# Row numbers by DMA instead of a copy, and 32 of 1024 rows per visit fetched by one-row DMAs, in a four-layer graph network

## The diff under test

The row numbers stay in HBM: SyncE sends each visit's 8 columns to the ring by a DMA (`load_slots`, in all four phases), and GpSimd waits for that DMA, with no copy and no read of the visit's pair. In both scatter sums the last indirect DMA fetches 96 rows instead of 128. SyncE and ScalarE fetch 16 of the other 32 each: a DMA brings 16 row numbers into SBUF, the engine waits for it, loads them into registers, and issues 16 one-row DMAs (`fetch_strays`). TensorE waits for these too. The loops of visits, of the node phases and of the last phase are aligned to a fetch block, and the back edge of VectorE's attention loop has a prefetch hint.

```diff
-    def serve(self, sp, users, turn=None):
+    def serve(self, sp, users, turn):
...
-        with eng.Fori(0, groups - 1) as g:
+        with in_one_block(self.nc, eng, groups - 1, hinted) as g:
...
-def gather_rows(vis, pool, table, width, slots, rows, copied, landed, free):
+def load_slots(vis, sp, slots, slotted, seen, visit):
+
+
+    i, r, v = visit
+    tile, _ = vis.pair(sp, i)
+    seen.wait(sp, v - R)
+    sp.nop(nofuse=True)
+    sp.dma_start(slots[:, r * G:(r + 1) * G], vis.srcs[:, ds(tile, G)]).then_inc(slotted[r], 16)
+    return tile
+
+
+def gather_rows(vis, pool, table, width, slots, rows, slotted, landed, free, last=P):
 
     g = vis.nc.gpsimd
-    copied.start(pool)
 
     def turn(visit):
         i, r, v = visit
-        tile, _ = vis.pair(pool, i)
 
         for used in free:
             used.wait(pool, v - R)
-        g.tensor_copy(slots[:, r * G:(r + 1) * G], vis.srci[:, ds(tile, G)]).then_inc(copied.sem, 1)
-        copied.wait(pool, v)
+        pool.wait_ge(slotted[r], (v - r) * (16 // R) + 16)
 
         g.nop(nofuse=True)
         for t in range(G):
-            g.indirect_dma_start(rows[:, r, t, 0:width], None, table,
-                                 bass.IndirectOffsetOnAxis(slots[:, r * G + t:r * G + t + 1], 0)).then_inc(landed[r], 16)
+            n = last if t == G - 1 else P
+            g.indirect_dma_start(rows[0:n, r, t, 0:width], None, table,
+                                 bass.IndirectOffsetOnAxis(slots[0:n, r * G + t:r * G + t + 1], 0)).then_inc(landed[r], 16)
 
     vis.loop(pool, turn)
 
 
+def fetch_strays(vis, eng, listed, strays, first, table, rows, heard, strayed, used, visit):
+
+    i, r, v = visit
+    tile, _ = vis.pair(eng, i)
+    used.wait(eng, v - R)
+    eng.nop(nofuse=True)
+    eng.dma_start(strays[:], listed[ds(tile + (G - 1), 1), first:first + STRAYS]).then_inc(heard, 16)
+    eng.wait_ge(heard, v * 16 + 16)
+    eng.nop(nofuse=True)
+    if (eng, "strays") not in vis.regs:
+        vis.regs[eng, "strays"] = [eng.alloc_register(f"stray{k}_{vis.nc.next_id()}") for k in range(STRAYS)]
+    numbers = vis.regs[eng, "strays"]
+    eng.load(numbers, strays[:])
+    for k in range(STRAYS):
+        row = eng.snap(numbers[k], min_val=0, max_val=NP - 1)
+        eng.dma_start(rows[first + k:first + k + 1, r, G - 1, :], table[ds(row, 1), :]).then_inc(strayed[r], 16)
...
 def wait_landed(eng, landed, r, v):
...
+def in_one_block(nc, eng, count, hinted=False):
+
+    return nc.Fori(0, count, engines=(eng.engine,), hint_back_edge=hinted, head_slot={eng.engine: 0})
...
-                vis.serve(sp, 4)
+                vis.serve(sp, 4, lambda visit: load_slots(vis, sp, slots, slotted, ev["z_"], visit))
...
-                vis.loop(dve, turn, 4)
+                vis.loop(dve, turn, 4, hinted=True)
...
+        strays = [sb(f"strays{k}", [1, STRAYS], I32) for k in range(2)]
+        strayed = [sem(f"strayed{r}") for r in range(R)]
+        heard = [sem("heard0"), sem("heard1")]
+        first = [P - 2 * STRAYS, P - STRAYS]
...
-                vis.serve(sp, 3)
+
+                def turn(visit):
+                    load_slots(vis, sp, slots, slotted, ev["agg"], visit)
+                    fetch_strays(vis, sp, listed, strays[0], first[0], table, rows, heard[0], strayed, ev["agg"], visit)
+
+                vis.serve(sp, 4, turn)
+
+            @block.scalar
+            def _(act):
+                vis.loop(act, lambda visit: fetch_strays(vis, act, listed, strays[1], first[1], table, rows, heard[1], strayed,
+                                                         ev["agg"], visit))
 
             @block.gpsimd
             def _(pool):
-                gather_rows(vis, pool, table, D, slots, rows, ev["copied"], landed, [ev["agg"]])
+                gather_rows(vis, pool, table, D, slots, rows, slotted, landed, [ev["agg"]], first[0])
...
                     wait_landed(pe, landed, r, v)
+                    pe.wait_ge(strayed[r], (v - r) * (32 * STRAYS // R) + 32 * STRAYS)
...
-                    tile, node = vis.pair(sp, i)
+                    tile = load_slots(vis, sp, slots, slotted, ev["scaled"], visit)
...
-        x=xp, src=by_tile(src), dst=by_tile(dst, -1), w1e=by_tile(np.asarray(edge_weight1)[:, 0]),
+        x=xp, src=by_tile(src), listed=np.ascontiguousarray(by_tile(src).T), dst=by_tile(dst, -1), w1e=by_tile(np.asarray(edge_weight1)[:, 0]),
```

More of the change, by code:

```diff
@@ L51 @@
 NSH = 16
+STRAYS = 16
 PAGE_LINKS = 11
@@ L142, in phase_semaphores, with build @@
     return sem
-def build(nc, x, src, dst, w1e, sh, ef, W0, W0T, WeT, aT, ln_scale, ln_bias, W1T, b1, W2b, W2scale,
+def build(nc, x, src, listed, dst, w1e, sh, ef, W0, W0T, WeT, aT, ln_scale, ln_bias, W1T, b1, W2b, W2scale,
           WlT, bl, WrT, gamma, beta, ident, iota, out):
@@ L170, in build @@
         dstf = psb("dstf", [P, T])
-        srci = psb("srci", [P, T], I32)
         identf = psb("identf", [P, P])
@@ L177, in build @@
         baseB = psb("baseB", [P, PG])
-        phase_visits(nc, dst, src, ident, iota, dstf, srci, identf, iotaf, epsc, meta, sums, aux,
+        phase_visits(nc, dst, ident, iota, dstf, identf, iotaf, epsc, meta, sums, aux,
                      visit_base, visit_pair)
-        env = (nc, dstf, srci, identf, iotaf, epsc, meta, pairs, baseB, sums, aux, visit_base, visit_pair)
+        env = (nc, dstf, src, identf, iotaf, epsc, meta, pairs, baseB, sums, aux, visit_base, visit_pair)
         with nc.sbuf_tensor("efw", [P, STEPS * EC * G * H], F32) as efw:
@@ L185, in build @@
         phase_node(env, 0, x, x1, table1, dict(scale=ln_scale, bias=ln_bias))
-        phase_sum(env, 1, table1, w1e)
+        phase_sum(env, 1, table1, w1e, listed)
         phase_node(env, 1, x1, x2, table2, dict(W=W1T, b=b1))
@@ L189, in build, with phase_visits @@
         phase_node(env, 2, x2, x3, table3, {})
-        phase_sum(env, 3, table3, None)
+        phase_sum(env, 3, table3, None, listed)
         phase_last(env, x3, table3, WlT, WrT, bl, gamma, beta, out)
-def phase_visits(nc, dst, src, ident, iota, dstf, srci, identf, iotaf, epsc, meta, sums, aux,
+def phase_visits(nc, dst, ident, iota, dstf, identf, iotaf, epsc, meta, sums, aux,
                  visit_base, visit_pair):
@@ L238, in _ @@
                 sp.dma_start(dsti[:], dst).then_inc(loaded, 16)
-                sp.dma_start(srci[:], src).then_inc(loaded, 16)
                 sp.dma_start(identf[:], ident).then_inc(loaded, 16)
@@ L256, in _ @@
                 pe.wait_ge(red, 1)
-                pe.wait_ge(loaded, 80)
+                pe.wait_ge(loaded, 64)
                 for j in range(2):
@@ L293, in _ @@
                 c(v.memset(aux[0:H, :], -1e9))
-                dve.wait_ge(loaded, 80)
+                dve.wait_ge(loaded, 64)
                 c(v.tensor_copy(dstf[:], dsti[:]))
@@ L385, in __init__ @@
     def __init__(self, env, sem):
-        (self.nc, self.dstf, self.srci, self.identf, self.iotaf, self.epsc, self.meta, self.pairs, self.baseB,
+        (self.nc, self.dstf, self.srcs, self.identf, self.iotaf, self.epsc, self.meta, self.pairs, self.baseB,
          self.sums, self.aux, self.visit_base, self.visit_pair) = env
@@ L399, in serve, with page @@
             sp.dma_start(self.baseB[:], self.visit_base[ds(pg, 1), :].to_broadcast([P, PG])).then_inc(self.page_loaded, 16)
-            if turn:
-                self.page(sp, pg, turn, 0)
-    def page(self, eng, pg, turn, depth):
+            self.page(sp, pg, turn, 0)
+    def page(self, eng, pg, turn, depth, hinted=False):
         assert depth <= R
@@ L420, in page, with loop @@
             turn(*(visit(groups * R - R, R + u - lag) if lag > u else None for lag in range(depth + 1)))
-    def loop(self, eng, turn, depth=0):
+    def loop(self, eng, turn, depth=0, hinted=False):
         npages = eng.value_load(self.meta[0:1, 0:1], min_val=1, max_val=PAGES)
         with eng.Fori(0, npages) as pg:
-            self.page(eng, pg, turn, depth)
+            self.page(eng, pg, turn, depth, hinted)
             eng.drain().then_inc(self.page_done, 1)
@@ L465, in wait_landed, with in_pairs @@
 def wait_landed(eng, landed, r, v):
     eng.wait_ge(landed[r], (v - r) * (16 * G // R) + 16 * G)
-def in_pairs(eng, turn):
+def in_one_block(nc, eng, count, hinted=False):
+    return nc.Fori(0, count, engines=(eng.engine,), hint_back_edge=hinted, head_slot={eng.engine: 0})
+def in_pairs(nc, eng, turn):
     turn((0, 0), None)
     turn((1, 1), (0, 0))
-    with eng.Fori(0, STEPS // 2 - 1) as half:
+    with in_one_block(nc, eng, STEPS // 2 - 1) as half:
         i = half * 2 + 2
@@ L545, in phase_first_table @@
 def phase_first_table(env, x, W0, W0T, aT, WeT, ef, efw, table0, sh, shx, CG):
-    nc, dstf, srci, identf, iotaf, epsc, meta, pairs, baseB, sums, aux, visit_base, visit_pair = env
+    nc, dstf, srcs, identf, iotaf, epsc, meta, pairs, baseB, sums, aux, visit_base, visit_pair = env
     with ExitStack() as ctx:
@@ L673, in turn @@
                         ins.then_inc(ev["projected"].sem, 1)
```

(40 more changed lines are left out.)

## What the kernel has to compute

```python
def reference(x, src, dst, edge_attr_16, edge_attr_9, edge_weight, edge_weight1, ...):
    h = relu(layernorm(x));  x = x + layer0(h)   # attention, 4 heads, softmax over dst
    h = relu(layernorm(x));  x = x + layer1(h)
    h = relu(layernorm(x));  x = x + layer2(h)   # tensor product with harmonics, summed over dst
    h = relu(layernorm(x));  x = x + layer3(h)
    return x

def layer1(x_hidden):                            # first scatter sum
    msg = x_hidden[src] * edge_attr[:, 0:1]
    agg = segment_sum(msg, dst, N)
    return gelu(gelu(agg) @ W.T + b)

def layer3(x):                                   # second scatter sum, with counts
    h = relu(x)
    agg = segment_sum(h[src], dst, N)
    cnt = segment_sum(ones, dst, N)
    out = (agg / maximum(cnt, 1)) @ W_l.T + b_l + h @ W_r.T
    return (out - mean(out)) * rsqrt(var(out) + eps) * gamma + beta
```

## Where the time went without the edit

| | before |
|---|---|
| median of 3 runs | 10631.02 us (10623.58 to 10634.59) |
| profiled execution: its time, its span | 10652.23 us, 10650.6 us |
| busy POOL, PE, DVE, ACT | 6627.9, 5904.6, 5872.3, 2457.0 us |
| DMA | 586.62 MB, 55 GB/s over the span |

### One profiled run, no edit

One profiled execution on the slowest core, in us unless ns is written; L12 is line 12 of the kernel. 1 busy time (PEld: TensorE's weight loads), 2 busy tenths in 40 slices (PEclk: granted clock), 3 DMA queues, 4 the chain that ended last, 5 costly groups with the idle time before them and its releaser, 6 DMA issues. The chain is left out here.

```text
span 10650.6 us, 153766 instructions
## 1 busy us (share of the span) xinstructions
PE 5904.6 (55%) x41435; PEld 5330.5 (50%) x41747; DVE 5872.3 (55%) x17648; ACT 2457.0 (23%) x7923; POOL 6627.9 (62%) x7605
## 2 busy tenths in 40 slices
PE   5677777777613333333335777777753555555554
PEld 4555555555413333333325767777753555555553
DVE  7788888888872222222247777777763222222225
ACT  2455555555530000000032322223220000000000
POOL 1566666666417777777736777777755777777750
PEclk7788988898855555555557888888876777777775
DMA  5221212122121111111132222222222111111112
GB/s 177 55 45 44 46 44 46 45 45 46 44 69 48 48 48 48 48 48 48 48 82 59 54 54 54 54 54 54 54 71 72 48 48 48 48 48 48 49 49 62
DMA packets 366149, 586.62 MB, mean 55 GB/s; under 512 B 114774, under 2 KB 243542, under 8 KB 365852
## 3 DMA queue, kind: packets, MB, share of 16 engines
q0 software_dynamic: 227776, 500.09, 18.5%
q1 hardware_dynamic: 138076, 83.95, 2.7%
HBM read 518.23 MB, written 65.35 MB: 55 GB/s over the span
## 5 line engine op out<-in xcount | busy, mean ns | idle before, releaser
L459 POOL DMA_INDIRECT s_rows<-table,s_slots x3328 | 3173.4, 954 | 1261.7 <-issue 929.9
L1287 PE MATMUL s_pagg<-s_hot,s_rows 128*128 128x128 f32 x6656 | 1289.0, 374 | 1542.7 <-DMA s_rows<-table,s_slots 1472.2
L1287 PEld LDWEIGHTS s_pagg<-s_hot,s_rows 128*128 128x128 f32 x6656 | 1235.9, 286 | 1595.6 <-issue 1595.6
L459 POOL DMA_INDIRECT p_rows<-table,p_slots x1664 | 1594.3, 958 | 630.7 <-issue 470.0
L459 POOL DMA_INDIRECT a_rows<-table,a_slots x1664 | 1590.6, 956 | 631.2 <-issue 428.2
L1455 PE MATMUL p_pagg<-p_hot,p_prod 128*128 128x128 f32 (+1 forms) x9984 | 1506.6, 325 | 677.2 <-issue 610.2
L1455 PEld LDWEIGHTS p_pagg<-p_hot,p_prod 128*128 128x128 f32 (+1 forms) x9984 | 1471.8, 228 | 712.1 <-issue 712.1
L1263 DVE TENSOR_TENSOR sums<-sums,s_pagg 128x128 f32 x416 | 120.1, 289 | 3083.0 <-PE s_pagg L1287 3083.0
L1285 PE MATMUL s_pagg<-s_hot,s_ones 128*128 128x128 f32 x3328 | 759.6, 421 | 1058.1 <-DMA s_rows<-table,s_slots 995.6
L1285 PEld LDWEIGHTS s_pagg<-s_hot,s_ones 128*128 128x128 f32 x3328 | 708.5, 324 | 1091.5 <-issue 928.4
L1062 DVE TENSOR_REDUCE a_tmax<-a_pz 128x4 f32<-128x512 f32 x1664 | 1133.5, 685 | 31.5 <-PE a_pz L874 14.4
(11 more groups left out here) (289 smaller groups left out, 8861.1 us busy)
## 6 DMA issues: line engine op xcount, KB each, us to landing
s_rows<-table,s_slots POOLq DMA_INDIRECT x3328
a_rows<-table,a_slots POOLq DMA_INDIRECT x1664
p_rows<-table,p_slots POOLq DMA_INDIRECT x1664
x<-n_xout SPq DMA_DIRECT2D x42, 448.0 KB
table<-n_hout SPq DMA_DIRECT2D x42, 448.0 KB
t_eft<-in_ef POOLq DMA_DIRECT2D x14, 960.0 KB, 8.3
shx<-t_fac SPq DMA_DIRECT2D x14, 960.0 KB, 3.9
p_fac<-shx SPq DMA_DIRECT2D x208, 64.0 KB
```

The source lines that it names most:

```text
L459: g.indirect_dma_start(rows[:, r, t, 0:width], None, table, bass.IndirectOffsetOnAxis(slots[:, r * G + t:r * G + t + 1], 0)).then_inc(land ...
L1287: ins = pe.matmul(pagg[:, q, 0, 0:P], rows[:, r, t, :], hot[:, q, t, :], start=(t == 0), stop=(t == G - 1))
```

## On the chip

About level: a run takes 0.2% more time than it did.

The changed kernel takes 10648.55 us (10635.13 to 10658.21, 15 runs) against 10627.83 us for the kernel before in the same sessions: a ratio of 1.002 (95% interval 1.0012 to 1.0028), 0.2% slower, so practically a standstill. The forecast was 11025 us.

What follows compares the result with a forecast made beforehand. The prediction took SyncE's series to pace both scatter sums at 12.4 us a visit: 10631 us + 670 us for the sums - 276 us gained elsewhere = 11025 us, with 10200 to 12000 us to hold it 8 times in 10.

Steps and rivals of the forecast that it cites:

- who paces: In both scatter sums the pace passes from GpSimd, at 10.78 us a visit, to SyncE, at 12.4 us likeliest.
- ScalarE's own series: ScalarE, without the slots DMA, stays about 1.1 us a visit shorter than SyncE.
- 13.0 us a visit for SyncE: Scatter sums: SyncE's two pair reads, wait for row numbers, register loads and 16 one-row issues add up to 13.0 us.
- 670 us more for both sums: At 12.4 us a visit for SyncE, the scatter sums lose 1.6 us in each of 416 visits.
- the one-row DMA: On SyncE in the scatter sums, each one-row issue with computed address takes about 0.48 us, sixteen 7.7 us a visit.
- The round trip with the register load: SyncE in the scatter sums: 2.2 us waiting for row numbers and 0.8 us loading 16 registers, each visit.
- the two reads of the pair with their issues: SyncE in the scatter sums reads a pair and issues one DMA in 1.14 us, twice a visit, 2.3 us.
- Lowering 13.0 to 12.4: SyncE's visit in the sums taken as 12.4 us, since part may be overlapped or a one-row issue be shorter.
- the aligned loops elsewhere: Aligned loops outside the attention and tensor product terms save 30 us.
- the prefetch hint: Attention: GpSimd's copy waited 272.8 us for VectorE; with the hinted back edge attention gains 100 us.
- The gain elsewhere: Attention 100 us, tensor product 146 us and aligned loops elsewhere 30 us, together about 276 us less.
- The other side: One-row DMAs of 0.33 us or less leave GpSimd pacing the sums at nearly 10.1 us, total about 10150; faster 0.32.

## Review

### Why the prediction missed

**Right: who paces.** The forecast said that in the scatter sums the pace passes from GpSimd to SyncE, because SyncE now does three things in series each visit: it sends GpSimd's row numbers, fetches 16 row numbers of its own and waits for them, and issues 16 one-row DMAs. It did: SyncE's visit lasts 11.84 us without a gap, and as GpSimd's row numbers leave SyncE's queue behind the rows of the visit before, GpSimd and TensorE go at the same pace. With the one-row DMAs of both engines left out the kernel took 9910.86 us and a visit 10.0 us. With ScalarE's sixteen alone it took 9899.94 us, so SyncE it was. ScalarE's own series was 9.87 us in that run, about 2 us shorter than SyncE's, where the forecast had 1.1.

**Mis-sized: what that costs.** The forecast added up 13.0 us a visit for SyncE, took 12.4, and so had 670 us more for both sums. Measured are 11.8 us against 10.87 before, 394 us more for both sums. The term that was too large is the one-row DMA: I took 0.48 us from a load that works out its own page address, and sixteen in a row took 6.70 us, 0.42 each, which is 1.0 us a visit less. The round trip with the register load was 2.78 us for my 3.0, and the two reads of the pair with their issues 2.36 us for my 2.3. Lowering 13.0 to 12.4 was a guess in the right direction, and too small.

**Mis-sized: what the rest gives.** I gave attention 100 us, the tensor product 146 and the aligned loops elsewhere 30, together 276; it was 214.7, 181.5 and about nothing, 396 us. In the tensor product it was 0.87 us a visit where I had 0.7 (10.9 to 10.0): the copy with its wait (0.67 us), and besides it slightly shorter indirect DMAs (958 to 948 ns, eight a visit) and a gap of 1.85 us that stood in about every twelfth visit before.

In attention I saw that GpSimd waited for VectorE, and counted on the prefetch hint. The hint gave nothing (10651.28 us without it); the alignment of the loops did. With neither, the kernel took 11042.55 us and attention 2512.6 us instead of 2318.0. Attention's instruction loads were 258 packets before, 10 after and 257 with plain loops, so the kernel before lost this time as well: about 195 of attention's 215 us are alignment, and taking the copy off GpSimd gave the other 20 (2532.7 to 2512.6). In the two sums and the tensor product the kernel before had 3 packets each, and nothing to win; but in the changed kernel the first sum would be 201 us longer without alignment, which the forecast did not see either.

**The step that failed** is thus the size of both sides of the balance, and in attention the cause as well. The one-row DMA on SyncE was priced at 0.48 us and measured 0.42, and with it the cost of the sums was put at 670 us and measured 394, 276 us too high. The gain elsewhere was put at 276 us and measured 396, 120 us too low, most of it in attention, where the hint was credited and aligned loops gave about 195 us. The forecast of +394 us net was the small difference of two large terms, and it came out as +20.7. That the two sides cancel almost exactly is chance: nothing ties the one to the other, and a time as before had been given a chance of 0.02.

**The other side, wrongly built.** I said that the way to a faster kernel was a one-row DMA of 0.33 us or less, which would bring SyncE to 10.4 us a visit and give the pace back to GpSimd at 10.1. By the forecast's own terms that sum is 2.3 + 2.2 + 0.8 + 16 x 0.33 = 10.6 us, and at 10.4 or 10.6 SyncE would still be the slower one. The measured visit spends 1.19 + 2.78 + 1.17 = 5.14 us around the sixteen issues, so by an estimate the pace goes back to GpSimd at (10.0 - 5.14) / 16, about 0.30 us, for each. It would also have been enough to shorten the series anywhere: without the round trip (the same 16 row numbers in every visit) the kernel took 9907.44 us with all 32 one-row DMAs in it, and with 8 rows per engine 9913.7 us.

"DMA: Bandwidth & Descriptors" of the Trainium skill (Anatomy of one DMA) puts the fixed part of a DMA at about 2.0 us for the path issued by GpSimd. The DMA of row numbers here goes by SyncE's queue, so no trace shows that figure itself: from the start of that DMA to the first row's, with the load of the registers in it, it took 2.06 us with eight registers and 2.6 to 2.8 with sixteen.

**Main cause of the measured outcome.** Two large effects cancel. Row numbers by DMA in place of the copy, with aligned loops, make the kernel 717 us faster (9910.86 us without the one-row DMAs): 176, 176 and 167 us in the first sum, the tensor product and the second sum, where the copy is gone from GpSimd's series, and 222 us in attention, mostly by alignment, in the profiled executions (742 us there, as that of the kernel before took 24 us more than its median). The one-row DMAs take 738 us back: SyncE's series of slots, round trip and sixteen issues lasts 11.8 us a visit, in 416 visits, where GpSimd needs 10.0. In exchange GpSimd's last indirect DMA is 0.02 us shorter.

**Left open.** The last 20 us. The two traces differ by 4 us the other way, and no run tells where the median's 0.2% lies. The kernel before itself has medians of 10627.83 and 10642.29 us on two occasions, 14 us apart, so one kernel differs by nearly as much from one occasion to the next. Also open is whether sending the row numbers ahead of the rows, by another order or queue, would help; it was not tried.

### What to carry to other kernels

Before work is moved off the engine that sets the pace, measure what that engine saves: an indirect DMA of 96 rows cost GpSimd 0.92 us and one of 128 rows 0.94, so there was nothing to move. Add up the series of the engine that takes it over, its round trips included, and compare it with the pace: with SyncE's series below 10.0 us a visit 32 one-row DMAs were free, at 11.8 us they cost 738 us. What the pace-setter waits for, here its row numbers, comes at the pace of the queue that sends it, so that queue belongs in the sum too. Look at the packets of the instruction queue phase by phase: a loop that reloads its code shows there. Where a change bundles several edits, sum each side on its own, since here 0.2% hid two effects of 7%.

### What the runs showed of the hardware

- A one-row DMA of 512 B with its row number in a register took 0.42 us of SyncE's queue (6.70 us for sixteen) and 0.38 us of ScalarE's (6.12 us).
- The time of an indirect DMA on GpSimd hardly hung on its rows: the shortest took 0.940 us where all fetched 128 rows, 0.931 us where one in eight fetched 112, and 0.917 us where one in eight fetched 96.
- The placement of a loop's code was worth 391 us of 11043 by alignment alone: 195 us in attention (257 packets of instruction loads against 10), 201 us in the first sum (260 against 15, with a visit of 16.3 us instead of 11.7 once in each pass of four), and nothing in the second sum (9 against 15), which has nearly the same loops at another place in the program.
- With the loops aligned, the prefetch hint on VectorE's back edge moved nothing: 10651.28 against 10648.55 us.
